# Eight more staging buffers, and an earlier scale, for the last weight matrices of a two-layer kernel

### Which function is being tuned?

```python
def _ternary(w):                                   # W1, W2 of layer 0
    scale = jnp.maximum(jnp.mean(jnp.abs(w)), 1e-08)
    return jnp.clip(jnp.round(w / scale), -1.0, 1.0)
...
w_scale = jnp.mean(jnp.abs(W)) + 1e-05             # W_dt and W_x of layer 1; weight likewise
W_q = jnp.clip(jnp.round(W / w_scale), -1.0, 1.0) * w_scale
...
xn = _layernorm(x)                                 # x: (8, 2048, 1024)
x = x + s0(xn) * silu(gelu(xn @ W1q.T + b1) @ W2q.T + b2)
xn = _layernorm(x)
x = x + s1(bitlinear(xn, W_dt), bitlinear(xn, W_x)) * silu(xn @ weight_q.T)
```

### Which lines change?

Staging buffers 8 to 15 are added. Each is a strided view of the region that held W1: 1 KB in each of four blocks' places, the places where four ternary L1 blocks are written later. The |L1| loads go through eleven buffers (these eight and 0 to 2). Ten blocks stay instead of three; the other 22 are loaded again through four buffers (0, 1, 14, 15) up to block 23 and two buffers after that. The |L1| sums are taken at up to 1.5 blocks per `p`. The scale moves from the end of the FFN half to `p` = 26 of it, and five blocks are turned ternary at `p` = 27 to 31; the rest follow at two places of each slice, one block ahead of the old order.

```diff
...
@@ -186,32 +187,43 @@
 
-        KEEP = 6
+        KEEP, KEEP1 = 6, 10
         SLOT = {}
...
             SLOT["t2", T] = (3, 4, 2, 0, 1)[(T - KEEP) % 5]
-        for i in range(32):
-            SLOT["a1", i] = i % 3
-        for b in range(3, 32):
-            SLOT["t1", b] = 2 if b == 3 else b % 2
+        for i in range(32 - KEEP1):
+            SLOT["a1", i] = (8, 9, 10, 11, 12, 13, 14, 15, 0, 1, 2)[i % 11]
+        for b in range(KEEP1):
+            SLOT["a1", 32 - KEEP1 + b] = b if b < 3 else 6 + b
+        for b in range(KEEP1, 32):
+            SLOT["t1", b] = (0, 1, 14, 15)[(b - KEEP1) % 4] if b < 24 else b % 2
         LOADS = list(SLOT)
...
 
+        def stage(k):
+            if k < 8:
+                return stg[k][:]
+            return w1all[:].rearrange("p (u c) -> p u c", c=1024)[:, 4 * (k - 8):4 * (k - 7), 512:768]
+
+        def like(ap, k):
+
+            return ap if k < 8 else ap.rearrange("p (a b) -> p a b", b=256)
+
         def w2_block(T):
...
         def l1_block(i):
-            return i + 3 if i < 29 else i - 29
+            return i + KEEP1 if i < 32 - KEEP1 else i - (32 - KEEP1)
 
...
             b = T - J
-            return ("a1", 29 + b) if b < 3 else ("t1", b)
+            return ("a1", 32 - KEEP1 + b) if b < KEEP1 else ("t1", b)
 
@@ -222,6 +234,15 @@
             return i % 4 == 3
+
+
+        def abs_at(p):
+            return range(p, p + 1) if p < 4 else range(min(32, 4 + (3 * (p - 4)) // 2), min(32, 4 + (3 * (p - 3)) // 2))
+
+        SCALE_P, EARLY = 26, 5
+
+        def tern_at(s, half):
+            return range(EARLY + 4 * s + 2 * half, min(32, EARLY + 4 * s + 2 * half + 2))
 
@@ -267,8 +288,10 @@
                         e.wait_ge(s_f1, J)
+                    elif k < 8:
+                        e.wait_ge(s_stb, G)
                     else:
-                        e.wait_ge(s_stb, G)
+                        e.wait_ge(s_td1, 4 * (k - 7))
                 elif pk == "a2":
@@ -293,7 +316,7 @@
                     src = l1p[:, i * 1024:(i + 1) * 1024]
-                e.dma_start(out=stg[k][:], in_=src).then_inc(s_S[k], 16)
+                e.dma_start(out=stage(k), in_=like(src, k)).then_inc(s_S[k], 16)
 
@@ -473,13 +496,12 @@
                     ffn1(g, p)
+                    if g == 1 and p == SCALE_P:
+                        e.wait_ge(s_n2, 4)
+                        scale(4, scl[:, 2:5], 2)
                     if g == 1 and p < 2:
...
                         omm(0, 5 + 2 * p, 5 + 2 * p)
-                if g == 1:
-                    e.wait_ge(s_n2, 4)
-                    scale(4, scl[:, 2:5], 2)
-                    e.wait_ge(s_scd, 3)
                 e.wait_ge(s_e3, 4 * g)
@@ -636,11 +658,14 @@
                 dst = w2q[w2_block(T)] if T < J else l1q[T - J]
-                e.tensor_scalar(dst[:], stg[SLOT[tern_src(T)]].bitcast(I32)[:], 1.0, -1.0, Alu.min, Alu.max, saturate=False)._wait_ge(
+                k = SLOT[tern_src(T)]
+                if T > J:
+                    e.wait_ge(s_td, T)
+                e.tensor_scalar(like(dst[:], k), stage(k).bitcast(I32), 1.0, -1.0, Alu.min, Alu.max, saturate=False)._wait_ge(
                     s_tw, T + 1).then_inc(s_td, 1)
...
             def absw(col, key, s):
-                e.tensor_reduce(absc[:, col:col + 1], stg[SLOT[key]][:], AxX, Alu.add, apply_absolute_value=True)._wait_ge(
+                e.tensor_reduce(absc[:, col:col + 1], stage(SLOT[key]), AxX if SLOT[key] < 8 else AxXY, Alu.add, apply_absolute_value=True)._wait_ge(
                     s_S[SLOT[key]], CNT[key]).then_inc(s, 1)
@@ -763,6 +788,19 @@
                 ep(0, c, c)
+            def l1_scale():
+                e.wait_ge(s_absa, 8)
+                e.wait_ge(s_absd, 24)
+                dv(e.tensor_reduce(wsum["dt"], absc[:, 48:56], AxX, Alu.add))
+                dv(e.tensor_reduce(wsum["x"], absc[:, 56:72], AxX, Alu.add))
+                m = dv(e.tensor_reduce(wsum["f"], absc[:, 72:80], AxX, Alu.add))
+                e.wait_ge(s_c, m)
+                e.nop().then_inc(s_sum, 1)
+                e.tensor_scalar(wscl["dt"], ps[:, 2048:2049], 1.0 / (D * D), 1e-5, Alu.mult, Alu.add)._wait_ge(s_scm, 3)
+                e.tensor_scalar(wscl["x"], ps[:, 2049:2050], 0.5 / (D * D), 1e-5, Alu.mult, Alu.add)
+                m = dv(e.tensor_scalar(wscl["f"], ps[:, 2050:2051], 1.0 / (D * D), 1e-5, Alu.mult, Alu.max))
+                e.reciprocal(scl[:, 18:21], scl[:, 10:13])._wait_ge(s_c, m).then_inc(s_scd, 1)
+
             rec_n = 0
@@ -773,37 +811,29 @@
                             ep(g - 1, 7, 7)
-                    if g == 1 and not act_abs(p):
-                        absw(l1_col(l1_block(p)), ("a1", p), s_absd)
+                    if g == 1:
+                        for i in abs_at(p):
+                            if not act_abs(i):
+                                absw(l1_col(l1_block(i)), ("a1", i), s_absd)
                     ln2_at(g - 1, p)
-                if g == 1:
-                    e.wait_ge(s_absa, 8)
-                    e.wait_ge(s_absd, 24)
-                    dv(e.tensor_reduce(wsum["dt"], absc[:, 48:56], AxX, Alu.add))
-                    dv(e.tensor_reduce(wsum["x"], absc[:, 56:72], AxX, Alu.add))
-                    m = dv(e.tensor_reduce(wsum["f"], absc[:, 72:80], AxX, Alu.add))
-                    e.wait_ge(s_c, m)
-                    e.nop().then_inc(s_sum, 1)
-                    e.tensor_scalar(wscl["dt"], ps[:, 2048:2049], 1.0 / (D * D), 1e-5, Alu.mult, Alu.add)._wait_ge(s_scm, 3)
-                    e.tensor_scalar(wscl["x"], ps[:, 2049:2050], 0.5 / (D * D), 1e-5, Alu.mult, Alu.add)
-                    m = dv(e.tensor_scalar(wscl["f"], ps[:, 2050:2051], 1.0 / (D * D), 1e-5, Alu.mult, Alu.max))
-                    e.reciprocal(scl[:, 18:21], scl[:, 10:13])._wait_ge(s_c, m).then_inc(s_scd, 1)
-                    for b in range(4):
-                        clip(32 + b)
+                    if g == 1 and p == SCALE_P:
+                        l1_scale()
+                    if g == 1 and p > SCALE_P:
+                        clip(32 + p - SCALE_P - 1)
                 for s in range(DC):
                     n = l1_evac(g - 1, s)
-                    if g == 1 and s < DC - 1:
-                        for b in range(2):
-                            clip(32 + 4 * (s + 1) + b)
+                    if g == 1:
+                        for b in tern_at(s, 0):
+                            clip(32 + b)
                     if s:
...
                     rec_n = l1_rec_b(g - 1, s, n)
-                    if g == 1 and s < DC - 1:
-                        for b in range(2, 4):
-                            clip(32 + 4 * (s + 1) + b)
+                    if g == 1:
+                        for b in tern_at(s, 1):
+                            clip(32 + b)
             l1_tail(G - 1, DC - 1, rec_n)
@@ -887,7 +917,7 @@
                 nm = "w2" if T < J else l1_kind(T - J)
-                e.activation(stg[k].bitcast(I32)[:], stg[k][:], Act.Copy, scale=wrec[nm])._wait_ge(s_S[k], CNT[key]).then_inc(s_tw, 1)
+                e.activation(stage(k).bitcast(I32), stage(k), Act.Copy, scale=wrec[nm])._wait_ge(s_S[k], CNT[key]).then_inc(s_tw, 1)
 
@@ -924,7 +954,7 @@
                     e.wait_ge(s_absa, n_abs(i, True) - 1)
-                e.activation(dump2[:], stg[k][:], Act.Abs, accum_out=absc[:, col:col + 1])._wait_ge(
+                e.activation(like(dump2[:], k), stage(k), Act.Abs, accum_out=absc[:, col:col + 1])._wait_ge(
                     s_S[k], CNT["a1", i]).then_inc(s_absa, 1)
@@ -997,27 +1027,28 @@
                         gelu(g, p)
-                    if g == 1 and act_abs(p):
-                        absa(p)
+                    if g == 1:
+                        for i in abs_at(p):
+                            if act_abs(i):
+                                absa(i)
                     ln2_at(g - 1, p)
+                    if g == 1 and p > SCALE_P:
+                        e.wait_ge(s_scd, 3)
+                        tern(32 + p - SCALE_P - 1)
                 rho_out(g - 1)
-                if g == 1:
-                    e.wait_ge(s_scd, 3)
-                    for b in range(4):
-                        tern(32 + b)
                 for s in range(DC):
...
                     e.activation(L["z"][:], L["z"][:], Act.Exp, bias=bdt[:, s:s + 1])._wait_ge(s_z, k + 1).then_inc(s_ez, 1)
-                    if g == 1 and s < DC - 1:
-                        for b in range(2):
-                            tern(32 + 4 * (s + 1) + b)
+                    if g == 1:
+                        for b in tern_at(s, 0):
+                            tern(32 + b)
                     e.activation(L["z"][:], L["z"][:], Act.Ln, bias=1.0)._wait_ge(s_E, k + 1).then_inc(s_ln, 1)
                     e.activation(L["al"][:], L["al"][:], Act.Exp)._wait_ge(s_dA, k + 1).then_inc(s_alp, 1)
-                    if g == 1 and s < DC - 1:
-                        for b in range(2, 4):
```

(12 more changed lines are left out.)

### Where does the old version spend its time?

The page is one execution under the profiler, slowest core; times in us unless marked ns, Lnnn a source line. Parts: engine busy times, 40 slices in busy tenths (PEclk is TensorE's granted clock), DMA queues, the critical chain, the costliest instruction groups (busy, mean ns, idle before and its releaser), DMA issues.

```text
span 1038.9 us, 11845 instructions; the slowest of 8 cores (1026.3 to 1038.9 us)
## 1 busy us (share of the span) xinstructions
PE 814.7 (78%) x3903; PEld 383.5 (37%) x3974; DVE 678.3 (65%) x1142; ACT 652.7 (63%) x829; POOL 94.7 (9%) x118
## 2 busy tenths in 40 slices
PE   2376559899587798986999999989999996467770
PEld 1352214444244343332454444435544442333220
DVE  5748759833466377687732489884238889529994
ACT  5678859946567667556587455567744555545661
POOL 0035300000200000010200001110000111000000
PEclk9999989999889899899899999999999999569885
DMA  8993169598756546666600023341003335102322
GB/s 248 346 348 109 62 182 329 194 283 266 176 184 218 158 147 122 144 154 129 126 16 1 1 31 48 50 65 54 1 0 24 46 53 65 27 1 12 29 21 20
DMA packets 31611, 116.61 MB, mean 112 GB/s; under 512 B 4352, under 2 KB 4608, under 8 KB 30272
## 3 DMA queue, kind: packets, MB, share of 16 engines
q1 hardware_dynamic: 21536, 88.58, 27.3%
q0 software_dynamic: 10016, 27.27, 17.6%
HBM read 98.01 MB, written 17.83 MB: 111 GB/s over the span
## 4 chain that ended last, share of the span: by engine, by line
PE 41%; issue 22%; ACT 13%; DMA 10%; DVE 9%; SPq 2%; POOL 1%; DVEq 0%; ACTq 0%; POOLq 0%
PE ps L361 13%; PE ps L397 11%; PE ps L371 10%; DMA stage<-l1p 5%; PE ps L459 3%; DMA stage<-w2p 3%; DMA w1f<-w1p 2%; ACT stage L890 2%; ACT hq L896 2%; ACT absdump L825 1%; SPq L251 1%; ACT x1n L956 1%; DVE w1q L634 1%; ACT xslot L964 1%; DVE l1q L639 1%
## 5 line engine op out<-in xcount | busy, mean ns | idle before, releaser
L397 PE MATMUL ps<-xslot,l1q 128*128 128x512 bf16 x1005 | 248.0, 406 | 47.8 <-DVE l1q L639 22.3
L361 PE MATMUL ps<-xslot,w1q 128*128 128x512 bf16 x994 | 237.9, 391 | 20.1 <-DVE w1q L634 10.8
L397 PEld LDWEIGHTS ps<-xslot,l1q 128*128 128x128 fp8e4 x1024 | 102.9, 103 | 186.8 <-issue 86.7
L371 PE MATMUL ps<-hq,w2q 128*128 128x512 bf16 x751 | 168.5, 379 | 0.8
L361 PEld LDWEIGHTS ps<-xslot,w1q 128*128 128x128 fp8e4 x1024 | 99.0, 100 | 137.1 <-issue 40.6
L896 ACT ACTIVATE hq<-ps,vp 128x512 bf16<-128x512 f32 x128 | 87.4, 693 | 74.2 <-PE ps L361 73.8
L371 PEld LDWEIGHTS ps<-hq,w2q 128*128 128x128 fp8e4 x768 | 75.1, 98 | 90.6
L1017 ACT ACTIVATE l_al<-l_al 128x512 f32<-128x512 f32 x32 | 20.2, 630 | 121.4 <-DVE l_al L680 121.4
L890 ACT ACTIVATE stage<-stage,scl 128x1024 int32<-128x1024 f32 x64 | 71.4, 1142 | 35.9 <-DMA stage<-w2p 18.1
L643 DVE TENSOR_REDUCE absc<-stage 128x1 f32<-128x1024 f32 x56 | 67.4, 1210 | 39.3 <-DMA stage<-l1p 29.7
L1058 POOL DMA_DIRECT2D outT<-l_c x32 | 28.2, 881 | 603.0 <-DVE l_c L714 603.0
(11 more groups left out here) (169 smaller groups left out, 1221.3 us busy)
## 6 DMA issues: line engine op xcount, KB each, us to landing
stage<-l1p SPq DMA_DIRECT2D x61, 512.0 KB, 4.9
stage<-w2p SPq DMA_DIRECT2D x58, 512.0 KB, 7.0
w1f<-w1p SPq DMA_DIRECT2D x8, 2048.0 KB, 40.1
outT<-l_c POOLq DMA_DIRECT2D x33, 256.0 KB, 6.0
xtile<-x SPq DMA_DIRECT2D x16, 512.0 KB, 14.8
xring<-xT POOLq DMA_DIRECT2D x27, 256.0 KB, 4.7
outT<-xring POOLq DMA_DIRECT2D x27, 256.0 KB, 5.2
xnspill<-xslot POOLq DMA_DIRECT2D x1, 1024.0 KB, 4.9
```

Of the source, the lines that this page charges most:

```text
L361: m = e.matmul(bank(b), w1q[p][:, c * 128:(c + 1) * 128], X[g][:, c, :], start=(c == 0), stop=(c == DC - 1))
L371: m = e.matmul(bank(b), w2q[j][:, c * 128:(c + 1) * 128], hq[j][:], start=(j == 0), stop=(j == J - 1))
L397: m = e.matmul(bank(w), l1q[4 * c + w][:, d * 128:(d + 1) * 128], src[:, d, :], start=(d == 0), stop=(d == DC - 1))
```

### How long did it take before?

| what | value |
|---|---|
| time of the kernel, median of 3 (range) | 1038.34 us (1034.01 to 1074.85) |
| profiled execution: its time / span of its slowest core | 1040.41 us / 1038.9 us |
| busy: PE / DVE / ACT / POOL | 814.7 (78%) / 678.3 (65%) / 652.7 (63%) / 94.7 (9%) us |
| chain that ended last, by engine | PE 41%, issue 22%, ACT 13%, DMA 10%, DVE 9% |
| of that chain, transfers of L1 weights (`stage<-l1p`) | 5% |
| idle of PE before the L1 matmuls (L397), behind DVE `l1q` L639 | 22.3 us |
| granted TensorE clock, die 0 / die 1 | 0.921 / 0.926 |

### What was predicted before the run?

The prediction took waits for L1 transfers before in-order |L1| sums, and a transfer on each L1 slice's chain, to bound group 1, not TensorE. Savings of 16 + 12 + 6 = 34 us gave 1004 us, 987 to 1021 in 8 of 10 cases.

### Did it help?

Run time went down by 1.3%.

The changed kernel took 1024.03 us (median of 4 runs) against 1036.8 us, a ratio of 0.987 with a 95% interval of 0.9836 to 0.9903: 13 us faster, where 34 were forecast. (Its profiled execution took 1020.95 us, the one of before 1040.41 us, so this pair shows 19.5 us, some microseconds more than the medians.) One execution of each kernel was in a slower state that any kernel can fall into, with a lower granted clock on one die (1091.54 us for the changed kernel), and the ratio leaves these out.

A forecast was written before the change was run, and what follows sets the result against it.

The forecast's parts named there:

- The bound: Group 1's FFN half: VectorE's 29.7 us wait for transfers before the in-order |L1| sums delays layer norm; TensorE does not bound it.
- the size of the FFN half: Group 1's FFN half, 96 us against group 2's 68: eleven buffers remove most of the wait, leaving 80 us, 16 less.
- 80 against 68: Group 1's FFN half taken at 80 us, not 68, because 24 sums of 1.21 us, 29 us of VectorE, stay.
- The slices: Group 1's L1 half: kept blocks and four buffers cut slices from 19 to 20 us to about 17, 12 us over five.
- The start: Start of group 1's L1 half: five early conversions take it out of the way, about 6 us.
- The other side: Strips' 1 KB pieces raise transfer cost by two thirds, DMA fills, sums and conversions wait: 1042 us; no separate chance given.
- 16 + 12 + 6: Group 1's predicted savings in us: FFN half, L1 slices and start of the L1 half, 34 us together.

### Why was the prediction wrong?

In this part the starts of ScalarE's 32 gelus mark the FFN half of group 1, and its eight gates (one in each slice) the L1 half; a stretch is the median of the eight cores in a profiled execution. Strips are the new buffers 8 to 15, in pieces of 1 KB.

**Main cause of the measured outcome.** Most of the 13 us comes from group 1's L1 half: from the first gate to the eighth it took 116.1 us instead of 125.4, and its start, from the last gelu to the first gate, 16.7 instead of 22.2. The two more buffers for the second loads are one part: with them taken back to two and all else kept, the kernel took 1029.08 us instead of 1024.03, and the slices 124.4 us (118 to 130 on the cores). The start is the other part, and it stayed at 16.9 us with two buffers. The forecast was 34 us; what failed is the FFN half, which had been given 16 us and got 2.7.

**The bound was right, but not the whole.** The forecast said that waits for L1 blocks, and not TensorE, bound group 1. On core 2 PE was busy for 71.8 us of the FFN half before and 72.3 after, while VectorE's wait for L1 blocks before its sums fell from 29.7 to 9.7 us. But with no load of the 22 blocks left to wait for, ten FFN blocks still took 26.3 us against group 2's 22.2.

**The step that failed: the size of the FFN half.** The forecast said that its 96 us against group 2's 68 us is what the sums and their waits make, and that 16 of the 28 us would go. Two things are wrong with it.

First, the stretch. The waits can act only between the first gelu and the last: on core 2 before, VectorE took its first L1 sums at 270 us, behind group 0's epilogue. Between the first gelu and the last the half took 78.1 us (32.8 + 26.0 + 19.3) against 65.5 us in group 2 (25.0 + 22.2 + 18.3). So 12.6 us were to be had, and not 28. The rest is group 0's epilogue ahead of the first gelu and the scale behind the last, which were counted in the half although the change does not shorten the one and the start of the L1 half was given the other.

Second, the order of the loads. The first 12 blocks gained 7.0 us, all of the excess they had but 0.8. The next ten lost 4.7 us, because the load of the first kept block waited for the sum of the block that had just been put into the same buffer: 12.1 us on core 2, 9 to 13 on every core, with seven loads into strips long free behind it in the one queue. With the seven strips loaded first and nothing else changed, those ten blocks took 26.4 us instead of 30.7 and the kernel 1018.48 us. Taking away the loads of all 22 blocks that do not stay, with the same sums, gave 26.3 us: nothing more was to be had from transfers there. The prediction had looked at how many buffers there are and not at which buffer follows which in the queue.

**What the sums cost as work.** The forecast reserved 12 us of the half (80 against 68) for 24 sums of 1.21 us on VectorE. Without the 22 sums whose blocks do not stay, 17 on VectorE and five on ScalarE, the first 22 FFN blocks took 48.1 us against 52.0 with them (one run): 3.9 us, though the 17 alone are 20.6 us of VectorE's time. The ten sums of the kept blocks were not taken away; at the same price all 32 would cost 5.7 us, an estimate, about half of the reserve.

**The slices: the right mechanism, from a start that was too high.** About 17 us each was forecast in place of 19 to 20, 12 us in all; it was 9.3. The seven intervals between gates averaged 17.9 us before (125.4 / 7) and 16.6 after: 19 to 20 was read from slices in the middle, and three of the intervals brought the gain (18.9, 20.6 and 20.6 us became 16.5, 17.0 and 17.1). So that the size came near is in part luck. The mechanism was the one named: ScalarE's waits for second loads in the L1 half of core 2 went from 13.3 to 2.6 us and, with two buffers, to 14.0. A transfer was said to lie on the chain of each slice; on core 2 one lay in four of the seven intervals before and in two late ones after (6.04 and 5.24 us), where the buffers are two again, as was said.

**The start: right size, wrong reason.** 6 us were credited to five conversions inside the FFN half; the start is 5.5 us shorter. With the conversions put back behind the half it took 17.4 us against 16.7, and the kernel 1024.74 us, so they are worth 0.7 us. The remainder fits the kept blocks, which spare two transfers of 3.68 and 4.85 us on the chain, and the earlier scale; the two were not told apart.

**The other side did not come.** The forecast's way to a slower kernel was that strips, which split rows into 1 KB pieces, raise a transfer's cost by two thirds and fill the transfer engines. Per byte they cost little more: in the trace of the changed kernel (core 2, 247 to 330 us) a packet of the load queue took 53.5 ns for 1 KB and 204.4 ns for 4 KB in the mean, so four small ones 5% more than a large one; by the medians, 46 and 159 ns, 16% more. The engines did become full, with a share of 0.99 from 272 to 297 us, but at 281 GB/s, and in that time the first 12 FFN blocks gained 7.0 us. The Trainium skill, "DMA: Bandwidth & Descriptors", section "Why small descriptors are slow (HBM only)", gives a fixed overhead of about 3 cycles per packet, 27% for 256 bytes; an estimate from it for 1 KB, at its 32 bytes a cycle, is 3 in 35, about 9%. The trace agrees in that the cost is of this size and far from two thirds.

**The sum.** In place of 16 + 12 + 6 the stretches show 2.7 + 9.3 + 5.5 = 17.5 us in the profiled executions, and the medians of all runs show 13.

### What carries over to other kernels?

When loads go out in one fixed order, as on this kernel's queue, adding buffers helps only as far as the queue's order follows the order in which the buffers come free: one load that waits for a buffer just filled stops every load behind it, so put loads into long-free buffers first. Before crediting a stretch's whole excess over a clean one to waits, cut it where the waits can act and see what lies at its ends. A second load per block wants enough buffers that a load goes out a whole step before its use; two were too few here, and four took the transfer off the chain of the slices that had them.

### What did the runs show of the hardware?

Loads into strips took longer to issue and to land: from 243 us to 325 us of the changed kernel on core 2, issuing one took the queue between 378 and 4107 ns (median 1241), while the last loads of W2 took 328 each. From 265 to 330 us they took 11.5 us from issue to landing against 9.5 for contiguous buffers (medians). The view of the issuing line (ns min/median/max, first and last start in us):

```profile
L319 SPq DMA_DIRECT2D w1f<-l1p x23: 378/1241/4107, 247.9 to 318.6; - x23
L319 SPq DMA_DIRECT2D stage<-l1p x9: 328/678/1222, 259.9 to 307.4; - x9
L319 SPq DMA_DIRECT2D stage<-w2p x3: 328/328/328, 243.6 to 247.5; - x3
...
DMA to landing us min/median/max: 6.4/10.5/15.7
```

Loads into contiguous buffers were slower too in that time (678 ns). In the L1 half, where the transfer engines' share was 0.55 (360 to 410 us), the six strip loads took 378 ns each (one 379) and the contiguous ones 328 in the median. So the strips themselves cost about 50 ns an issue, and the long times came where the engines were full (share 0.99 from 272 to 297 us).

The granted clock of TensorE rose in the L1 half, from 0.92 between 370 and 497 us before to 0.99 between 364 and 480 us after on core 2 (1.0 is 2.4 GHz, and the other level is 1.2 GHz). PE's busy time there is 106.98 and 103.71 us, so in a stretch shorter by 11 us the engine stood idle for 12.3 us instead of 20.0. On the eight cores the clock was 0.91 to 0.93 before and 0.96 to 0.99 after. So where the engine stood idle for less, the granted clock was higher; how much of the slices' 9.3 us is the clock was not told apart from the waits.
